# A new merge order of four lanes and five common chains on each engine of a decoder kernel

## The diff under test

```diff
@@ -82,22 +82,22 @@
 
 MERGE = {
     "tensor": (
-        "23230123012031222301320202303213201020312130221123120323023013321231031003220112301203102230212330031230130030"
-        "1100011c11311031020123013ccc1c313013021c32c2021cc2320310232020232020303123122013210010120201211010101012312131"
-        "0300312030110320310312321301202102301332130132312132302321030032130312020230302233232223333111111"),
+        "03032023102310300130203013032312030120313001230210120102313010132311231231022013201230100132000213131120310210"
+        "212211223232212333c10123132c32cc2c302310213c0ccc12013213012013013203213132032101132130302301322021301301301301"
+        "0302121132332101002130210301312031220132101232310210323012310123120312012100323023322032232322000"),
     "scalar": (
-        "23223013s20011s3ssss22wws2s30s312w0023013022131021w23300122211232033332102320130012201120313310230033001301101"
-        "11c10020132013cgcc1cc3c13c0c132c2c201ccccc2c302320203202301231201230102102012101101013210133102303031020131302"
-        "02113012132321233233200303100102221332323233111"),
+        "0300332ss2210ss3ssw100sw3031ss0w23013200321123301w210300012300112230310303111231210202132023310112313131021022"
+        "22223101c0132132cg32cc2ccc3c0c213c0ccccc1cc2310120130323211303210131203230132021301300131032012321012301032110"
+        "12301303120233201223101211213320003030223220322"),
     "vector": (
-        "w002223330213110123220332012wwwwwww232301130022103102222www22wwww22w331200100003333002211223333100311111203311"
-        "22223321002203201122222121333303120000330333333320002000000211112122322222211131011111300000000100001333111111"
-        "111133333313gggccggggggccgggggggggggggggcccccccc0011ccccc33c2ii2iiiiiiiiiiiiiiiiiiiiiiiiiiiiiiiiiiiiiiiiiiiccc"
-        "ccciiiiiiiiiiiiiiiiii203023ii1iiii12iiiiiiiii0iiii2iiii2i2i0i300iiiiiiiiiiii2iiiiiiiiiiiiiiiiiiii3iiiii3301iii"
-        "11110000213111000000022211111001100032222211322033111002213333333220010012332033111132210310000000332222112333"
-        "323111212103222220330000033333222222233333331111111"),
+        "w00013330223211201300233003301ww3ww20wwwwww213001200002331100230013330233wwwww33130000112233033111122221100001"
+        "12201220010123000000112231333223111121333033333301111011100000000022221012132221222222111111211112132222232222"
+        "233233333333gggcccgggggggggggggggggggggccccccccc0022ccc1133iiiiiiiiiiiiiiiiiiiiiiiiiiiiiiiiiiiiiiiiiiiccciiiii"
+        "iiiiiiiiiiiiiiiiicccccc01102233i1iii0iiiiiiiii3iii1iii112iiiiii3ii3i3ii0i1iiiii00iiiiii2iii322iiiiiiiiiii0iiii"
+        "iiii2130111333000111113113333233000000011211220013310033222220221130111131221220011332111121330330003032203310"
+        "033333122221211200001102222222333323332222220000000"),
     "gpsimd": (
-        "2301ww22w0w3230w1ww1w23022130330012110130132010133202123220033110011022123330123"),
+        "0321ww0033w0w13120w2www100321331102221230231002211330123113300221133001302221302"),
 }
 CHAINS = {"g": ("gates",), "c": ("conv",), "i": ("inverse",), "s": ("sizes",), "w": ("quant",)}
```

## What the kernel has to compute

```python
x = x + L0_attn(layernorm(x))               # 16 heads of 8, causal window of 64
x = x + L0_xattn(layernorm(x), ctx, mask)   # 8 heads of 64, 77 context rows
x = x + L0_ffn(layernorm(x))                # top 2 of 8 experts, plus a shared silu gate
x = x + L1_attn(layernorm(x))               # gated delta rule, below
x = x + L1_xattn(ctx, ctx, layernorm(x))    # 16 heads of 8, with biases
x = x + L1_ffn(layernorm(x))                # weights quantised to -1, 0, 1; top 1 of 8 experts

# L1_attn: 16 value heads over 8 key heads of 64
mixed = silu(depthwise_conv4(h @ W_qkv.T));  q, k, v = split(mixed)
z = h @ W_z.T;  beta = sigmoid(h @ W_b.T);  g = -exp(A_log) * softplus(h @ W_a.T + dt_bias)
for t in range(128):
    S = S * exp(g_t)
    S = S + k_t (x) ((v_t - S k_t) * beta_t)
    o_t = S q_t
out = rmsnorm(o * silu(z)) * norm_weight @ W_out.T
```

## The kernel as it stood

| | before |
|---|---|
| time, median of 3 (us) | 432.35 (431.74 to 433.76) |
| profiled execution (us) | 432.85, span 431.0 on its slowest core, 426.0 on its fastest |
| mean granted TensorE clock by core | 0.835 to 0.855 |
| PE / DVE / ACT / POOL busy (us of the span) | 345.4 / 298.9 / 193.6 / 109.6 |
| PE weight loads, beside the matmuls | 259.5 |
| HBM read, written | 11.27 MB, 0.27 MB |

### Profiler output for the unedited kernel

How to read it: one execution, slowest core, us unless ns; L and a number is a source line. 1 busy time by engine, 2 the same in 40 slices (tenths; PEclk the granted TensorE clock), 3 DMA queues, 4 the chain that set the end, 5 groups by cost and what they waited for, 6 DMA issues and landing times. The chain is left out here.

```text
span 431.0 us, 7181 instructions; the slowest of 8 cores (426.0 to 431.0 us)
## 1 busy us (share of the span) xinstructions
PE 345.4 (80%) x2829; PEld 259.5 (60%) x2829; DVE 298.9 (69%) x668; ACT 193.6 (45%) x393; POOL 109.6 (25%) x96
## 2 busy tenths in 40 slices
PE   0869886989999999923172569995899899989995
PEld 0524764778888534401042569764678787768994
DVE  4497788684876695799999984988013636686653
ACT  0499443477762268613142212323233532449911
POOL 2017176851420119850030002220203501111000
PEclk9995897999999999985595555598599955789998
DMA  6998400000000000001000000000000000000000
GB/s 147 269 266 164 167 3 0 0 2 2 3 2 0 0 0 2 0 0 37 0 2 2 2 0 2 2 0 2 2 2 0 2 2 2 0 2 2 8 1 20
DMA packets 11117, 12.00 MB, mean 28 GB/s; under 512 B 3350, under 2 KB 8774, under 8 KB 11084
## 3 DMA queue, kind: packets, MB, share of 16 engines
q1 hardware_dynamic: 9420, 11.00, 9.7%
q10 hardware_dynamic: 1664, 0.54, 0.5%
HBM read 11.27 MB, written 0.27 MB: 27 GB/s over the span
## 5 line engine op out<-in xcount | busy, mean ns | idle before, releaser
L1073 POOL TENSOR_TENSOR delta_norm<-delta_norm,minus_half 128x8 f32<-128x8 f32 x8 | 13.3, 1665 | 108.1 <-DVE delta_norm L1125 108.1
L196 POOL TENSOR_TENSOR rstd<-spread,minus_half 128x1 f32<-128x1 f32 x24 | 13.7, 572 | 88.0 <-DVE spread L189 88.0
L858 PE MATMUL ps<-delta_wv,delta_xT 128*128 128x512 f32 x64 | 32.1, 648 | 0.2 <-ACT delta_ba L988 0.2
L1098 DVE TENSOR_TENSOR all_lanes<-ps,all_lanes 128x512 f32<-128x512 f32 x32 | 20.1, 692 | 6.5 <-POOL all_lanes L1066 4.3
L1066 POOL TENSOR_TENSOR all_lanes<-all_lanes,delta_beta 128x1024 f32<-128x1024 f32 x8 | 15.2, 1896 | 34.0 <-ACT all_lanes L1008 34.0
L1302 DVE TENSOR_TENSOR delta_x<-delta_x,delta_prod 128x30 f32<-128x30 f32 (+14 forms) x60 | 22.2, 370 | 1.9
L858 PEld LDWEIGHTS ps<-delta_wv,delta_xT 128*128 128x128 f32 x64 | 13.0, 213 | 15.1 <-issue 15.1
L1292 DVE TENSOR_TENSOR delta_prod<-delta_x 128x30 f32<-128x30 f32 (+14 forms) x60 | 19.9, 331 | 1.9
L952 PEld LDWEIGHTS ps<-all_lanes 128*128 128x128 f32 x128 | 19.9, 244 | 1.8 <-issue 0.8
L952 PE MATMUL ps<-all_lanes 128*128 128x64 f32 x128 | 20.7, 330 | 0.1
L1032 ACT ACTIVATE all_lanes<-ps 64x512 f32<-64x512 f32 x16 | 9.5, 592 | 23.8 <-PE ps L944 18.4
(11 more groups left out here) (290 smaller groups left out, 957.0 us busy)
## 6 DMA issues: line engine op xcount, KB each, us to landing
delta_wv<-in_L_attn_conv SPq DMA_DIRECT2D x4, 512.0 KB, 15.1
quant_n<-in_L_ffn_expert_w SPq DMA_DIRECT2D x1, 1024.0 KB, 8.0
early_context_wkv<-in_L_xattn_Wkv SPq DMA_DIRECT2D x1, 512.0 KB, 5.6
routed_w<-in_L_ffn_w1T SPq DMA_DIRECT2D x1, 512.0 KB, 5.1
routed_w<-in_L_ffn_w2T SPq DMA_DIRECT2D x1, 512.0 KB, 5.9
routed_w<-in_L_ffn_w3T SPq DMA_DIRECT2D x1, 512.0 KB, 6.1
early_delta_raw<-in_L_attn_WqkvT SPq DMA_DIRECT2D x2, 256.0 KB, 8.1
delta_wqk<-in_L_attn_WqkvT SPq DMA_DIRECT2D x1, 512.0 KB, 17.4
```

Source lines behind the costliest of these rows:

```text
L858: mm = nc.tensor.matmul(bank(T, b, 0), D_.xT[:, b, k:k + 128], D_.wv[:, k, 512 * h:512 * h + 512], start=(k == 0), stop=(k == 3))
L1098: mm = nc.vector.tensor_tensor(by_key_head(out[h][:, b, :, :])[:, :, r, :, :], product, by_key_head(D_.gd[h][:, b, :, :])[:, :, r, :, :], ...
```

## Measured

Change in run time: -2.5%.

The new order takes 422.01 us (median of 4, 420.48 to 422.47) against 432.35 us before (median of 3); the ratio is 0.9749, 95% interval 0.9706 to 0.9791, so about 11 us less. Executions in which the cores of one die ran slower than the others, at a lower clock, are in no ratio here; one of the kernel before, at 445 us, was such.

The account below looks back on a forecast made before the run. Three limits in turn: no full engine up to 120 us, VectorE from 160 to 240, TensorE from about 253. 432.35 less 1.5 us (taps) and 1.5 us net (a twentieth of the other gaps) gives 429.4 us, range 421.5 to 436.5.

Parts of the forecast that it names:

- The reordered tail can't bring much: From 400 us to the last matmul at 425 us TensorE has hardly a gap, so new order there gains little.
- The clock as a term of the sum: TensorE's granted clock, seen at 0.63 then 0.52 from 160 to 240 us; priced only in a slower case, about 438 us.
- the wait on VectorE: One wait for a late lane costs its own length, like 7.9 us waits elsewhere; with matmuls at 0.52 behind, about 438 us.
- Gaps return under other names: Of 47 us of reachable gaps on VectorE and TensorE most come back, since strings mostly exchange lane numbers; 1.5 us net gained.
- VectorE's gaps: VectorE's idle time from 160 to 240 us, where it is the limit: 9.8 us that order can reach.
- Convolution taps moved to the end of the first inverse: Six of 24 taps, 0.74 us each, leave the first inverse's inside, so it ends earlier; 1.5 us gained.
- The way to a slower end: Last lane's gram reaches the inverse later, or its output finds no lane ready; about 438 us; slower by over 0.5% 0.26.
- The table loads of ScalarE: Nine ACT table loads of 1.28 us, 388 to 408 us, lie beside busy TensorE; new string has nine switches there too.

## Looking back

### Why the prediction was right in direction and short in size

The main cause of the 11 us (432.8 to 421.9 us by the ratio) is the later part of the new order, from TensorE's first step on the inverse on. It keeps TensorE supplied while VectorE places the second half of the inverse; that closes gaps, and TensorE stays at full clock for the last third. With the new later part behind the old beginning the kernel took 406.0 us, 26.8 less: on the slowest cores 12 us of that is shorter busy time and 14 us closed gaps. The new earlier part costs 10 to 16 us, as idle time of TensorE, and the whole keeps the difference: the same 2829 matmuls took 330.5 us in place of 345.4, while idle time rose by 4.5 us.

That gaps bring the low clock is shown from both sides. With nothing but 13 spare matmuls in the gaps of the old order the time fell to 425.3 us (ratio 0.9828), and the two long stretches at half clock, from 299 and from 347 us, were gone on all eight cores (on two of them another, of 21 us, came from 314 us). With nothing but one stop of 4.9 us at that place in the new order a core went from 414.0 to 435.0 us, 17 us of the 21 being longer busy time at half clock. The Trainium skill, "TensorE: Matmul & The Clock Gate", Part 1, describes the low rate as the default state that activity releases; these two runs agree with it in direction.

Point by point:

- **Faster, some 3 us, range 421.5 to 436.5 us.** The direction held and the time lies at the low end of the range; the size was off by a factor of 3.6. That it lies in the range at all is in part luck: a gain of 20 to 27 us and a loss of 10 to 16 us, neither of them in the sum, left 11.
- **"The reordered tail can't bring much", since TensorE was busy 108.4 of 120 us from 280 to 400 us and without a gap after that.** This is the step that failed. A full engine was taken for one that order can't help. But 38.2 us of that busy time ran at half clock. The new later part, on the old earlier part, took 406 us: it was worth 27 us, 12 of them busy time (345.4 to 333.5) and 14 idle time (85.6 to 71.2).
- **The clock as a term of the sum.** The prediction saw 0.52 behind the wait on VectorE and priced it only for the case of a loss. The windows that it was made from show 0.83, 0.84 and 0.82 between 280 and 400 us; it gave them no price, and took the idle time there, 11.6 us, at its own length. The stop of 4.9 us put into the new order cost about four times its length at that place.
- **Gaps return under other names, 1.5 us net from a twentieth of them.** (A twentieth of the 37.2 us outside VectorE's gaps is 1.9 us.) On the whole kernel the idle sum did stay near (85.6 to 90.1 us), but as the sum of two large parts of opposite sign: the later part takes 14 us away (old earlier part), the earlier part adds 19 (new later part, 71.2 to 90.1).
- **Convolution taps moved to the end of the first inverse let it end earlier, 1.5 us gained.** The first half happened, and the gain did not follow. From its first copy to its first placed copy the first inverse took 37.9 us in place of 48.6. But it was entered later, at 198.6 in place of 185.3 us, so that it was placed no earlier (236.5 us, before 233.9 us). And TensorE needed the moved taps: it waited 46.3 us for taps in place of 15.4 us, and its first matmul on the inverse came at 256.6 in place of 229.2 us. Over the eight cores it came between 248.1 and 256.6 us, and before between 224.9 and 230.1 us. The prediction looked at what the move gives VectorE and not at who waits for the taps. That this is what makes the new earlier part slower is read from the traces of the four orders, not tried by itself.
- **The way to a slower end: the last lane comes late out of the routed stage and holds up the inverse.** The lateness did happen: the last lane's first delta matmul started at 161.8 us in place of 147.6, and the inverse was entered 13.3 us later. By the time it was placed only 2.6 us of that were left, so the loss came mostly by the wait for the taps. The new earlier part cost 9.6 us with the old later part (432.8 to 442.4) and 15.9 us with the new one (406.0 to 421.9). It was outweighed by the later part, and not absent.
- **The table loads of ScalarE bring nothing.** It executes 391 instructions in place of 393, and no run puts a cost or a gain on them.

What stays open: why a given core falls to half clock again near 314 us with the gaps filled and another does not; what the six taps cost when they alone are moved; and which single swap in the later part matters. One candidate was not tried by itself: before, the last lane's `p.1` stood behind the 7.7 us of the second `spread` on VectorE, and its first step on the inverse came at 269 us when the other three had theirs by 232; in the new order the four stand within 6 us of each other.

### What to carry to other kernels

When an engine looks saturated, multiply its busy time by its granted clock before calling it a floor: time at the low clock can be won back by order alone. Here 108.4 us at 0.82 to 0.84 would be about 90 us at full clock, an estimate from these rows and at the low end, since small matmuls gain less than a factor of two (32 of 32x32 took 1.06 us at half clock and 0.69 us at full). A TensorE gap in front of a long dense stretch is priced by what the clock does behind it (here a stop of 4.9 us cost 21), so keep independent matmuls in reserve for the moments when all lanes wait for one shared step. Filling such gaps with spare matmuls tests this in one run; here it paid when the fill was about as long as the gaps (7 us in 8), and not at twice that. Before moving work behind a shared step, look for who waits for that work. And cut a large reorder in halves and cross them: here the halves were worth -27 and +10 to +16 us, and the sum of 11 hid that the old beginning with the new end takes 406 us.

### What the runs showed that I had not expected

- Work added made the kernel faster: 13 matmul calls more, 7.4 us less. Twice as many (some 15 us of work in 8 us of gaps) gave it all back, 433.3 us.
- Cores that run one program drift apart with the clock: with 23 spare matmuls in the gaps up to 304.6 us, 419.7 and 437.0 us in the same execution, clock 0.883 and 0.841.
- A gap isn't the only way down. With the 13 spare matmuls in the gaps, core 7 fell to 0.51 from 314 to 334 us, though TensorE's only gap between 303 and 314 us was 0.16 us; what it did there were mostly small matmuls, 32x32 and 64x64 with projections between them. Core 4 had the same steps and stayed at 1.00. So to be busy (20.0 of these 20 us) did not by itself keep the clock up.
- The order before, which had been taken as one finished piece, loses 27 us in its later part, and the new order loses 16 us in its earlier part.
